# Attention of layer 0: one 64-row visit of TensorE per double step, with keys, maxima and values in other PSUM banks and another order

## The edit

TensorE's order in a double step becomes: first maximum, shift and low scores of both steps, second maximum, high scores of both steps, keys, values or transposes, weights times values. The shift now opens a score bank and the high scores close it. Keys of double step g go to bank 0 or 2 by turns; the maxima use bank 1 and the bank of the keys beside it; values and transposes use bank 1 and the bank of the keys of the double step before. Maxima of a key chunk, values and transposes come one double step later than before, the spread maxima stand in bank 1 instead of 0. VectorE reads the first maximum in two halves, each with its own signal, copies the raw output after it, and subtracts keys last; ScalarE copies keys after the exponentials instead of before.

```diff
+    return 0 if g % 2 == 0 else 2
+
+
+def max_banks(g, i):
+
+    other = keys_bank(g) if i == 0 else keys_bank(g - 1)
+    return min(other, 1)
+
+
 def pieces_of_double_steps():
...
-            g = max(keys_at(m, c), FIRST)
             if (m, c) != (1, 0):
-                ahead[g].append(("keys", m, c))
+                ahead[keys_at(m, c)].append(("keys", m, c))
             for i in range(2):
-                top[g].append(("max", m, c, i))
+                top[keys_at(m, c) + 1].append(("max", m, c, i))
     for c in range(CHUNKS):
-        behind[(PAIRS - 2) * TWOS + c] += [("turn_a", 0, c), ("turn_b", 0, c)]
+        behind[(PAIRS - 2) * TWOS + c + 1] += [("turn_a", 0, c), ("turn_b", 0, c)]
     for quad in range(1, UNITS // 2):
         for c in range(TWOS):
-            behind[(2 * quad - 1) * TWOS + c] += [("values", quad, 2 * c), ("values", quad, 2 * c + 1)]
+            behind[(2 * quad - 1) * TWOS + c + 1] += [("values", quad, 2 * c), ("values", quad, 2 * c + 1)]
     return ahead, top, behind
+
+
+def users_of_banks(ahead, top, behind):
+
...
+    before, last = {}, {0: ("keys", 0, CHUNKS - 2), 1: ("spread", 0), 2: ("max", 0, CHUNKS - 1, 0)}
+
+    def use(piece, banks):
+        before[piece] = [(last[bank], bank) for bank in banks]
+        for bank in banks:
+            last[bank] = piece
+
+    use(("keys", 1, 0), [keys_bank(FIRST - 1)])
+    for g in range(FIRST, END):
+        for piece in top[g]:
+            use(piece, [max_banks(g, piece[3]), max_banks(g, piece[3]) + 1])
+        for piece in ahead[g]:
+            use(piece, [keys_bank(g)])
+        for piece, bank in zip(behind[g], (1, keys_bank(g - 1))):
+            use(piece, [bank])
+        for m in range(1, UNITS):
+            if g == spread_at(m):
+                use(("spread", m), [1])
+    return before
 
 
...
-        def bank_of(piece, alone):
-            if piece[0] == "keys":
-                return piece[2] % 2 * 5 if alone else 0
-            if piece[0] == "values":
-                return piece[2] % 2 + (6 if alone else 0)
-            if piece[0] == "max":
-                return 1 + 2 * piece[3] if alone else 1
-            return 1 if piece[0] == "turn_b" else 0
+        def bank_of(piece, g):
+            kind = piece[0]
+            if kind == "keys":
+                return piece[2] % 2 * 5 if g is None else keys_bank(g)
+            if kind == "values":
+                return piece[2] % 2 + 6 if g is None else (keys_bank(g - 1) if piece[2] % 2 else 1)
+            if kind == "max":
+                return 1 + 2 * piece[3] if g is None else max_banks(g, piece[3])
+            return keys_bank(g - 1) if kind == "turn_b" else 1
 
         with nc.Block() as block:
             @block.sync
...
+                prepare(("keys", 1, 0), FIRST - 1)
                 for g in range(FIRST, END):
-                    for piece in ahead[g]:
-                        prepare(piece)
                     if g < END - 1:
                         for step in (2 * g + 2, 2 * g + 3):
                             weights(step // STEPS, step % STEPS)
-                    for piece in behind[g]:
-                        prepare(piece)
+                    for piece in ahead[g] + behind[g]:
+                        prepare(piece, g)
                     for m in range(2, UNITS):
...
-                        dve.tensor_reduce(part_max[:, :, i, c], psum[:, bank:bank + 2, 0:width], AX, ALU.max).then_inc(m_read, 1)
+                        if i == 0:
+                            for h in ((0, 1) if bank == 1 else (1, 0)):
+                                dve.tensor_reduce(part_max[:, h, i, c:c + 1], psum[:, bank + h, 0:width], AX,
+                                                  ALU.max).then_inc(m_read, 1)
+                        else:
+                            dve.tensor_reduce(part_max[:, :, i, c], psum[:, bank:bank + 2, 0:width], AX, ALU.max).then_inc(m_read, 1)
                     if kind == "turn_a":
                         c = piece[2]
                         dve.wait_ge(ctx_hi, 2 * c + 1)
...
                 for g in range(FIRST, END):
-                    for piece in ahead[g] + top[g][:1]:
-                        prepare(piece)
+                    for piece in top[g][:1]:
+                        prepare(piece, g)
+                    if g % TWOS == 0 and g > 0:
+                        keep_raw(g // TWOS - 1)
+                    for piece in top[g][1:]:
+                        prepare(piece, g)
+                    for m in range(1, UNITS):
+                        if g == keys_at(m, CHUNKS - 1) + 1:
+                            maxima(m)
                     if g >= END - TWOS:
                         keep_output_part(2 * (g % TWOS))
-                    for m in range(1, UNITS):
-                        if g == spread_at(m):
-                            shifts(m)
                     if g // TWOS % 2 == 0 and g >= 2 * TWOS:
                         if 1 <= g % TWOS <= QUARTERS:
                             invert(g // TWOS - 1, g % TWOS - 1)
                         if g % TWOS == QUARTERS + 1:
                             scale_raw(g // TWOS - 1)
-                    for piece in top[g][1:]:
-                        prepare(piece)
-                    for m in range(1, UNITS):
-                        if g == keys_at(m, CHUNKS - 1):
-                            maxima(m)
-                    for piece in behind[g]:
-                        prepare(piece)
                     for m in range(1, UNITS):
                         for h in range(2):
                             if g == low_queries_at(m, h):
                                 low_queries(m, h)
                     if g % (2 * TWOS) == TWOS:
                         divide(g // TWOS - 1)
+                    due = [m for m in range(1, UNITS) if g == spread_at(m)]
+                    turning = [piece for piece in behind[g] if piece[0] in ("turn_a", "turn_b")]
+                    for piece in turning:
+                        prepare(piece, g)
+                    for m in due:
+                        shifts(m)
+                    for piece in ahead[g]:
+                        prepare(piece, g)
                     if g >= END - TWOS:
                         keep_output_part(2 * (g % TWOS) + 1)
-                    if g % TWOS == TWOS - 1 and g > 0:
-                        keep_raw(g // TWOS)
+                keep_raw(UNITS - 1)
...
+                def wait_for_banks(piece):
+                    for (kind, m, *at), bank in before[piece]:
+                        if kind == "keys":
+                            pe.wait_ge(k_lo, (m * CHUNKS + at[0] + 1) * 2)
+                        elif kind == "values":
+                            pe.wait_ge(v_kept, m * STEPS + at[0] + 1)
+                        elif kind == "max":
+                            pe.wait_ge(m_read, (m * CHUNKS + at[0]) * READS + (3 if at[1] else 1 if bank == 1 else 2))
+                        elif kind == "spread":
+                            pe.wait_ge(shift_ready, m + 1)
+                        else:
+                            pe.wait_ge(ctx_lo, 2 * at[0] + (2 if kind == "turn_b" else 1))
...
-                            last = pe.matmul(psum[rows(h), 0, i * P:(i + 1) * P], neg_max[:, at:at + 1].to_broadcast([P, HD0]),
+                            last = pe.matmul(psum[rows(h), 1, i * P:(i + 1) * P], neg_max[:, at:at + 1].to_broadcast([P, HD0]),
...
-                def begin_scores(m, step):
+                def shift_scores(m, step):
                     bank = 4 + 2 * (step % 2)
                     if m * STEPS + step >= 2:
                         pe.wait_ge(p_ready, m * STEPS + step - 1)
-                    pe.wait_ge(k_lo, (m * CHUNKS + step // 2 + 1) * 2)
-                    for h in range(2):
-                        for j in range(2):
-                            kt = 2 * step + j
-                            pe.matmul(psum[:, bank + h, j * L:(j + 1) * L], keys[:, m % 2, h, kt * P:(kt + 1) * P],
-                                      q_hi[:, m % Q_SLOTS, h, :], start=j == 0, stop=False)
-
-                def shift_scores(m, step):
-                    bank = 4 + 2 * (step % 2)
                     if step == 0:
                         pe.wait_ge(shift_ready, m + 1)
                     for h in range(2):
                         pe.matmul(psum[:, bank + h, :], ones_r[rows(h), :],
-                                  shift[rows(h), m % 2, None, :].to_broadcast([HD0, 2, L]), start=False, stop=False)
-
-                def finish_scores(m, step):
+                                  shift[rows(h), m % 2, None, :].to_broadcast([HD0, 2, L]), start=True, stop=False)
+
+                def low_scores(m, step):
                     bank = 4 + 2 * (step % 2)
+                    pe.wait_ge(k_lo, (m * CHUNKS + step // 2 + 1) * 2)
                     if step == 0:
                         pe.wait_ge(q_lo_ready, 2 * m + 2)
                     for j in range(2):
```

(82 more changed lines are left out.)

## The program it belongs to

```python
def _attention(q_in, k_in, v_in):
    q = _split_heads(q_in)
    k = _split_heads(k_in)
    v = _split_heads(v_in)
    s = jnp.einsum('bhid,bhjd->bhij', q, k) * SCALE
    p = jax.nn.softmax(s, axis=-1)
    o = jnp.einsum('bhij,bhjd->bhid', p, v)
    return _merge_heads(o)
...
q_in = x @ Wq + _lora(x, q_down, q_up, q_alpha)
end = context.shape[1] - IPA_TOKENS
org_ctx = context[:, :end, :]
k_in = org_ctx @ Wk + _lora(org_ctx, k_down, k_up, k_alpha)
v_in = org_ctx @ Wv + _lora(org_ctx, v_down, v_up, v_alpha)
out = _attention(q_in, k_in, v_in)
...
x = x + _L0_xattn_ref(_layernorm(x, axis=-1), ctx_768, ...)
x = x + _L0_attn_ref(...)
x = x + _L0_ffn_ref(...)
x = x + _L1_xattn_ref(...)
x = x + _L1_attn_ref(...)
x = x + _L1_ffn_ref(...)
```

## Baseline

| what | number |
|---|---|
| median time, 3 runs | 2002.29 us (2000.6 to 2005.73) |
| span of the profiled execution | 2003.2 us |
| TensorE (PE) matmul busy over the span | 1821.4 us (91%) |
| VectorE (DVE), ScalarE (ACT), GpSimd (POOL) busy | 994.6, 1026.5, 668.9 us |
| 850 to 1000 us: PE, DVE, ACT, POOL busy | 149.69, 92.91, 77.87, 91.03 us |
| granted TensorE clock in that stretch | 1.00 |
| maximum read, L872 DVE, 128x1024, x256 | mean 1225 ns |
| key copy, L786 ACT, 64x512, x256 | mean 593 ns |
| key subtraction, L863 DVE, 64x512, x256 | mean 689 ns |
| exponential, L808 ACT, 128x1024, x240 | mean 1022 ns |

### Profiler output for the unedited kernel

How to read it: one execution, slowest core, us unless ns; L and a number is a source line. 1 busy time by engine, 2 the same in 40 slices (tenths; PEclk the granted TensorE clock), 3 DMA queues, 4 the chain that set the end, 5 groups by cost and what they waited for, 6 DMA issues and landing times. The chain is left out here.

```text
span 2003.2 us, 32608 instructions
## 1 busy us (share of the span) xinstructions
PE 1821.4 (91%) x13272; PEld 1277.3 (64%) x13272; DVE 994.6 (50%) x1502; ACT 1026.5 (51%) x1395; POOL 668.9 (33%) x331
## 2 busy tenths in 40 slices
PE   6889999999999999999999776779999999666999
PEld 2567777777667777777766544448445744344887
DVE  3566666675665756566561244337001500374665
ACT  1245555555545555555541231216898799434443
POOL 2007566575555756556583213003000100110000
PEclk9899999999999999999997888789999999877999
DMA  5450000000301200000030200024652555200220
GB/s 194 129 191 7 6 11 6 17 6 7 95 7 51 98 6 17 1 17 6 1 81 4 63 0 0 19 63 111 136 101 51 127 96 96 85 1 32 87 95 21
DMA packets 80804, 107.38 MB, mean 54 GB/s; under 512 B 22088, under 2 KB 63792, under 8 KB 76560
## 3 DMA queue, kind: packets, MB, share of 16 engines
q1 hardware_dynamic: 78160, 103.75, 19.4%
q10 hardware_dynamic: 2496, 1.54, 0.3%
HBM read 62.77 MB, written 21.50 MB: 42 GB/s over the span
## 5 line engine op out<-in xcount | busy, mean ns | idle before, releaser
L773 POOL TENSOR_TENSOR sums<-sums,probs 128x1024 f32<-128x1024 f32 x224 | 532.6, 2378 | 335.8 <-ACT probs L808 319.2
L872 DVE TENSOR_REDUCE part_max<-psum_banks 128x2 f32<-128x1024 f32 (+1 forms) x256 | 312.8, 1225 | 129.7 <-PE psum_banks L1046 127.7
L808 ACT ACTIVATE probs<-psum_banks 128x1024 f32<-128x1024 f32 x240 | 233.6, 1022 | 115.0 <-PE psum_banks L1093 114.5
L863 DVE TENSOR_TENSOR keys<-psum_banks,keys 64x512 fp32r<-64x512 f32 x256 | 176.3, 689 | 186.6 <-ACT keys L786 182.3
L2487 ACT ACTIVATE probs<-psum_banks,k_inv_norm 128x1024 f32<-128x1024 f32 x256 | 258.0, 1267 | 2.1 <-PE psum_banks L2502 2.1
L1107 PE MATMUL psum_banks<-probs,values 128*64 128x256 f32 x2048 | 251.0, 388 | 0.0
L786 ACT ACTIVATE keys<-psum_banks 64x512 fp32r<-64x512 f32 x256 | 151.8, 593 | 173.7 <-PE psum_banks L1021 170.1
L1107 PEld LDWEIGHTS psum_banks<-probs,values 128*64 128x64 f32 x2048 | 136.6, 137 | 87.2 <-issue 30.9
L791 ACT ACTIVATE values<-psum_banks 128x512 f32<-128x512 f32 x128 | 76.6, 599 | 200.6 <-PE psum_banks L1033 200.6
L2514 PE MATMUL psum_banks<-probs,values 128*32 128x256 f32 x2048 | 166.0, 397 | 3.0 <-ACT probs L2487 3.0
L1075 PEld LDWEIGHTS psum_banks<-q_hi,keys 128*128 128x128 f32 x1024 | 141.6, 192 | 13.1 <-issue 1.8
(11 more groups left out here) (430 smaller groups left out, 2865.0 us busy)
## 6 DMA issues: line engine op xcount, KB each, us to landing
k_pairs<-keys SPq DMA_DIRECT2D x192, 128.0 KB, 4.1
c_parts<-ctx_parts SPq DMA_DIRECT2D x48, 256.0 KB, 3.7
wk_pair<-wkv_parts SPq DMA_DIRECT2D x16, 256.0 KB, 2.9
wv_quad<-wkv_parts SPq DMA_DIRECT2D x8, 512.0 KB, 3.8
ctx_parts<-cA_hi SPq DMA_DIRECT2D x2, 2048.0 KB, 11.4
ctx_parts<-cA_lo SPq DMA_DIRECT2D x2, 2048.0 KB, 12.9
ctx_parts<-cB SPq DMA_DIRECT2D x2, 2048.0 KB, 17.6
w_gate_up<-in_L_ffn_gate_proj_w SPq DMA_DIRECT2D x8, 512.0 KB, 3.8
```

The costliest lines, as they stand in the source:

```text
L773: pool.tensor_tensor(sums[:, :, :, :], probs[:, 0, :, :, :] if step == 1 else sums[:, :, :, :], probs[:, step % SLOTS, :, :, :], ALU.add). ...
L808: act.activation(probs[:, step % SLOTS, :, :, :], scores, ACT.Exp, scale=SCALE0).then_inc(p_ready, 1)
L863: dve.tensor_tensor(keys[rows(1 - h), m % 2, h, columns_of(c)], psum[rows(h), bank, :], keys[rows(h), m % 2, h, columns_of(c)].bitcast(F32 ...
L872: dve.tensor_reduce(part_max[:, :, i, c], psum[:, bank:bank + 2, 0:width], AX, ALU.max).then_inc(m_read, 1)
```

## Timing with the edit

The edit saved 1.4% of the run time.

The kernel after takes 1978.07 us (median of 4 runs, 1976.06 to 1979.34) against 2004.01 us of the kernel before beside it: ratio 0.9864 with a 95% interval of 0.9848 to 0.988, taken over the single runs (the two medians divided give 0.9871). The profiled execution's span fell from 2003.2 to 1976.5 us.

What follows compares the result with a forecast made beforehand. The prediction took TensorE to bound the attention of layer 0, through its queue time per double step. It summed 2002 - 26 (visits) - 6 (transposes) + 5 (new waits) = 1975 us, range 1962 to 1992.

Steps and rivals of the forecast that it cites:

- the visits: Layer 0's attention: one TensorE visit to 64-row matmuls fewer in 120 double steps, 0.2 to 0.3 us each; 26 us gained.
- the transposes: Context transposes stop sharing their bank with a maximum read just before; most of an 8.1 us wait returns, 6 us gained.
- new waits: Second maximum's bank, next first maximum's keys, and divisions before the key subtraction at unit turns: 5 us charged.
- two conditions that just fit: Per double step: half the first maximum read before the second; keys ready at 5.5 us of some 5.6 us.
- The strongest way to the other side: Maximum read, exponentials and key copies do not fit; TensorE waits 0.4 us in 120 double steps: about 2026 us; slower 0.12.

## Looking back

### Why the time came out as predicted, and the sum behind it was wrong

The prediction said 1975 us, measured are 1978.07 us. Its direction and size were right, its sum was not: of its terms one was far too large (the visits, 26 us), one had the wrong sign (the transposes, 6 us gained), one was too small (new waits, 5 us), and the two largest parts of the gain were missing. That the total came within 3 us is luck: the errors cancelled.

**The main cause of the gain lies in the last unit of the attention, and the prediction has no term for it.** The change also moved the preparation of the output weights, which runs only in this unit and in pieces ("output parts"). Before, an odd output part and the next even one stood side by side in TensorE's queue and each needed VectorE's result of the one before, so TensorE waited 1.5, 0.9, 0.9 and 0.8 us. The last scores stood directly ahead of the last weights times values, and TensorE then waited 3.3 us for GpSimd's sums of their exponentials. Two of these places in the timeline before, the waits in brackets:

```profile
1057.80 1.13 PE L1138 MATMUL psum_banks<-o_up,o_downT 32*128 32x256 f32 x4
1059.84 1.55 PE L1138 MATMUL psum_banks<-o_up,o_downT 32*128 32x256 f32 x4 [0.91 <-DVE wo L925]
...
1125.53 1.12 PE L1115 MATMUL psum_banks<-sums,ones 128*64 128x256 f32 x4 [3.32 <-POOL sums L776]
```

After, scores or weights times values stand between two output parts, and an output part between the last scores and the last weights times values. With the idle time went much of the slow clock: before, the granted clock was at 0.5 (the 1.2 GHz level) for 20.5 us of this unit in four pieces, after for 6.8 us in one piece. Idle 7.6 us plus half of 13.7 us is 14.4 us, and the unit fell from 81.8 to 67.7 us. Moving this one piece alone, with everything else as before, brought the kernel from 2004.5 to 1991.1 us, half of the whole gain, and the unit from 81.8 to 68.4 us. The diff shows the move in TensorE's loop, but the prediction has no word on it.

**The start gave another 7.6 us, also not forecast.** The kernel before put four maxima into the first double step, all through the same banks, and TensorE waited 4.2 us for their reads and 2.2 us for a key subtraction, and lost about 3.4 us by a lower clock (0.83 instead of 1.00 over 20.4 us). With the maxima one double step later, the spreading behind them and nothing else changed, the first weights times values came 5.1 us sooner. The rest is argued from the trace of the kernel after: no read is waited for, the key subtraction is waited for 1.5 us instead of 2.2 us, the clock does not drop, and a wait of 1.6 us for ScalarE's key copy is new.

**The visit saved: predicted 26 us, found 0.06 us in a plain double step and 0.25 us in one with values; the 14 units in the middle gave 4.5 us net of their new waits.** The step that failed priced the second visit of TensorE to 64-row matmuls in full, at 0.2 to 0.3 us, 120 times. Plain double steps fell only from 5.99 to 5.93 us; 120 times that is 7 us, an estimate. In this kernel a visit has no fixed price; it is paid at its borders. Putting the second maximum back between high scores and keys cost 0.25 us per plain double step, putting it back between keys and weights times values cost 0.04 us. The kernel before had arranged its two visits well: one was left towards the weights times values (the maximum took 0.32 us there, 0.43 us where keys or values followed), the other was entered from them. Merging removed this cheap exit and one entry, kept the dear exit, now in front of the high scores (0.43 us for the maximum and 0.11 us in the high scores), and set keys directly before the weights times values, which costs a new 0.08 us. This balance is read from the timelines; the two placements of the maximum are what runs show. The Trainium skill, on the page "TensorEngine Tiling (Array Packing)", section "Key Properties", says that changing the tiling mode drains TensorE. The gaps of about 0.1 us at such changes in these traces agree.

**In double steps with values the gain was real, 0.25 us each (8.56 to 8.31), and for another reason in good part.** Before, the second value piece used the bank that the second maximum had just filled and waited for its read, 0.12 us, and restarted with another 0.1 us. After, high scores and keys lie in between. With the second maximum put back between high scores and keys the value matmuls again waited for its read, and these double steps lost 0.21 us more than the plain ones. That term was not in the prediction.

**New waits: predicted 5 us, found about 9 us, and the place was right.** The prediction named two conditions that just fit: VectorE has read half of the first maximum when the second comes 0.9 us later, and the keys that ScalarE copies behind two exponentials are there for the next first maximum. Both held: plain double steps run at 5.90 to 5.95 us almost without waiting. But at the turn of every second unit the four reciprocals and the product of the division stand before the key subtraction, and the second maximum's bank is not free until that is done. The timeline of the kernel after there:

```profile
195.87 1.79 DVE L934 RECIPROCAL raw_out<-raw_out 128x64 f32<-128x64 f32 x4
...
197.70 0.85 DVE L938 TENSOR_TENSOR qT<-raw_out 128x256 f32<-128x256 f32 x1
...
198.57 1.41 DVE L891 TENSOR_TENSOR keys<-psum_banks,keys 64x512 fp32r<-64x512 f32 x2
...
200.81 0.50 PE L1081 MATMUL psum_banks<-keys,q_hi 64*128 64x512 f32 x2 [1.18 <-DVE keys L891]
```

These double steps took 9.6 us (one of them 10.05) where the others take 8.31, seven times 1.3 us or more. No run moved the division alone.

**The transposes: predicted 6 us gained, found 2.7 us lost.** The wait for a maximum's read is gone. Its 8.1 us were those of TensorE's weight loads; its matmuls had waited 6.2 us, so that no more than this was to be had. But the subtractions of the transposes now stand before that of the keys on VectorE, and the maxima behind wait for them. Waits of the kernel after, 200 to 1100 us (the first row belongs to the turns of units above, the others almost wholly to the transposes):

```profile
PE psum_banks L1081 <- DVE keys L891: 7.1, 6, 1.2
PE psum_banks L1081 <- DVE cB L914: 4.3, 6, 0.8
PE psum_banks L1081 <- DVE part_max L902: 2.8, 4, 0.7
PE psum_banks L1099 <- DVE cA_lo L909: 2.2, 1, 2.2
```

In this unit TensorE was idle for 10.0 us instead of 6.4. The unit also has 6.8 us at the lower clock instead of 3.4 us, worth 1.7 us. One run bears on the cause: with the second maximum put back between high scores and keys, and VectorE's order left as it is in the kernel after, the same unit took 64.6 us instead of 71.1, with 3.9 us of idle time and no lower clock. So the loss hangs on the second maximum standing directly behind the low scores, where it has to wait for VectorE; placed later, the unit takes 3.8 us less than in the kernel before. Of such differences about 1 us is scatter: with only the output parts moved, which leaves this unit as it was, it took 67.2 us instead of 68.4.

The strongest way to the other side was 2026 us by 0.4 us of waiting in each double step. It did not come in the change, but it is the kind of thing that happened when the second maximum was put behind the keys: 2144 us, with TensorE waiting for VectorE's reads in nearly every double step with values. Beyond its own small saving, merging the visits thus gives VectorE both maxima early. The new order also allows maxima to be one double step late: in the kernel before, lateness alone cost 3.7 to 3.9 us in most units, because nothing stood between the last maximum and the shift.

### What to carry to other kernels

Before pricing what a change is named after, walk through the diff for every statement that changes its place in the queue of the bottleneck engine, the rare ones at the start and the end too, and list that engine's waits stretch by stretch: here 7.6 us of idle time in the last unit, with the clock that went with it, were worth more than 120 merged visits. A switch of the matmul's shape was paid here by what stands on both sides of it, so count the borders before and after, not the visits. And ask what a reordering gives the other engines: two maxima early in the double step keep VectorE ahead, the same maxima later stall TensorE although its own work is the same.

### What the runs showed of the hardware

A pair of 64-row matmuls with 512 columns each took 0.235 us of TensorE in the middle of other 64-row work, 0.32 us as the last before the weights times values, and 0.43 us as the last before matmuls with 128 rows and 128 columns of weights; those then lost another 0.1 us. The same pair entered from keys and left to the weights times values also took 0.43 us, but nothing was lost behind it.

The granted clock fell to its half level also where the records show no idle time. In the kernel after, TensorE is busy by the records throughout the last unit, from 1054.5 us with matmuls of 8 columns, and yet the clock was at 0.50 (the 1.2 GHz level) from 1057.6 us on for 6.8 us. Windows view, columns as in the windows above:

```profile
1031.90:1057.60 25.70, 25.70 (x196) 18.47 (x194) 8.34 (x16) 7.75 (x8) 20.91 (x9) 1.00 0.25 61
1057.60:1064.40 6.80, 6.80 (x34) 6.34 (x33) 1.81 (x5) 0.43 (x1) 0.40 (x1) 0.50 0.00 0
```

The Trainium skill, "TensorE: Matmul & The Clock Gate", section "What's actually happening", says that the throttled state is the default and activity releases it. Whether the trace agrees depends on what counts as activity, and no run here settles that: the level fell without an idle time in the records, behind 3 us of matmuls of 8 columns. In the run of the kernel before with its maxima one double step later, a drop of 3.4 us or more followed twelve of the fourteen chains of waits of 1.6 and 0.5 us at the ends of units.
